# A residual addition on VectorE, one step later in a loop over attention groups

**Profile.** The page is one execution under the profiler, slowest core; times in us unless marked ns, Lnnn a source line. Parts: engine busy times, 40 slices in busy tenths (PEclk is TensorE's granted clock), DMA queues, the critical chain, the costliest instruction groups (busy, mean ns, idle before and its releaser), DMA issues.

```text
span 947.6 us, 14530 instructions
## 1 busy us (share of the span) xinstructions
PE 767.7 (81%) x4843; PEld 390.7 (41%) x4843; DVE 718.0 (76%) x1748; ACT 494.2 (52%) x996; POOL 461.6 (49%) x677
## 2 busy tenths in 40 slices
PE   2649768777752799898898998888999989889887
PEld 1437546454541133343433433434344334343354
DVE  5795896969732988778788787787877877878733
ACT  0333324325201066666666766766666667666663
POOL 5422373453627445545455446455554564555422
PEclk9889979979967589999999999999999999999999
DMA  6100011020131222021020220220201202200002
GB/s 199 33 1 1 1 34 34 1 68 0 34 67 54 47 35 35 2 35 26 10 35 6 31 36 2 34 33 4 35 16 21 36 1 35 35 2 1 2 24 67
DMA packets 26905, 27.79 MB, mean 29 GB/s; under 512 B 3024, under 2 KB 20304, under 8 KB 26704
## 3 DMA queue, kind: packets, MB, share of 16 engines
q1 hardware_dynamic: 26832, 26.87, 14.1%
HBM read 18.08 MB, written 8.39 MB: 28 GB/s over the span
## 4 chain that ended last, share of the span: by engine, by line
PE 54%; DVE 18%; ACT 15%; issue 10%; POOL 3%; DVEq 0%; ACTq 0%; POOLq 0%
PE PC L780 14%; PE PB L755 11%; ACT area L1137 8%; PE PA L744 8%; PE PD L804 4%; PE PD L823 3%; PE PA L625 2%; PE PA L633 2%; ACT area L1087 2%; DVE area L1510 2%; DVE area L1478 2%; DVE PA L1612 2%; PE PA L587 1%; ACT area L1116 1%; PE PD L815 1%
## 5 line engine op out<-in xcount | busy, mean ns | idle before, releaser
L1612 DVE CUSTOM_DVE_ANT_0 PA<-PA,strip 128x896 f32<-128x896 f32 (+7 forms) x512 | 378.0, 782 | 65.7 <-PE PA L744 61.6
L1137 ACT ACTIVATE area<-PB 128x512 f32<-128x512 f32 (+1 forms) x512 | 284.8, 587 | 155.3 <-PE PB L755 154.9
L755 PE MATMUL PB<-area 99*128 99x512 bf16 (+3 forms) x768 | 216.6, 331 | 51.4 <-ACT area L1137 28.8
L744 PE MATMUL PA<-area 96*128 96x512 bf16 (+3 forms) x768 | 201.2, 338 | 30.7 <-DVE area L1612 28.3
L755 PEld LDWEIGHTS PB<-area 99*128 99x128 bf16 x768 | 66.4, 97 | 179.2 <-ACT area L1137 103.3
L1324 POOL TENSOR_SCALAR_AFFINE_SELECT area<-area 128x256 f32<-128x256 f32 x160 | 64.5, 407 | 130.8 <-ACT area L1137 129.5
L780 PE MATMUL PC<-area 128*32 128x512 f32 (+2 forms) x1152 | 126.2, 541 | 0.0
L744 PEld LDWEIGHTS PA<-area 96*128 96x128 bf16 x768 | 70.9, 99 | 100.6 <-DVE area L1612 60.4
L1324 POOL TENSOR_SCALAR_AFFINE_SELECT cossin<-cossin 128x512 f32<-128x512 f32 (+1 forms) x64 | 44.2, 691 | 121.1 <-ACT cossin L1137 121.1
L561 PE MATMUL PC<-ident,area 128*128 128x128 f32 x128 | 22.8, 307 | 68.0 <-DVE area L1510 37.6
L1612 DVE DVE_READ_ACCUMULATOR2_ANT area<- 128x1 f32 x512 | 73.0, 143 | 0.0
(11 more groups left out here) (154 smaller groups left out, 1298.9 us busy)
## 6 DMA issues: line engine op xcount, KB each, us to landing
qparts<-area SPq DMA_DIRECT2D x24, 128.0 KB, 2.4
kparts<-area SPq DMA_DIRECT2D x24, 128.0 KB, 2.4
area<-qparts SPq DMA_DIRECT2D x16, 192.0 KB
area<-kparts SPq DMA_DIRECT2D x16, 192.0 KB
x_all<-in SPq DMA_DIRECT2D x4, 512.0 KB, 4.1
area<-qparts SPq DMA_DIRECT2D x16, 128.0 KB
area<-kparts SPq DMA_DIRECT2D x16, 128.0 KB
out<-area SPq DMA_DIRECT2D x8, 256.0 KB, 2.3
```

Of the source, the lines that this page charges most:

```text
L744: last = mm(PA[:, max_bank(u) + s0 // 512, 0:sw], qst[par][0:KA, j, tb * P:(tb + 1) * P], kst[par][0:KA, j, s0:s0 + sw], start=True, stop= ...
L755: last = mm(PB[:, (BEFORE[k] + p) % 2, h * w:(h + 1) * w], kst[par][0:KM, HP[k] * p + h, s * P:(s + 1) * P], qst[par][0:KM, HP[k] * p + h, ...
L1137: av(probs[k % SLOTS][:, hp * p:hp * (p + 1), off:W], PB[:, (BEFORE[k] + p) % 2, 0:hp * w].rearrange("p (h t) -> p h t", h=hp), ACT.Exp).t ...
L1612: v.tensor_tensor_reduce(scores, scores, strip[:, T - w:T], 1.0, -3.4e38, ALU.add, ALU.max, mx[:, tb // CT, tb % CT, j:j + 1]).then_inc(ma ...
```

**Old kernel.**

- time, median of 3 runs: 949.14 us (948.04 to 951.09)
- the profiled execution: 949.35 us, span 947.6 us
- TensorE matmuls busy: 767.7 us, 81%
- VectorE busy: 718.0 us, 76%
- ScalarE busy: 494.2 us, 52%
- GpSimd busy: 461.6 us, 49%
- down projection's addition, L1665: 6.8 us busy in 16, idle before it 44.5 us, for TensorE L823
- row maxima, L1612: 378.0 us busy, idle before them 65.7 us, 61.6 us of it for TensorE L744
- exponentials into `area`, L1137: 284.8 us busy in 512, idle before them 155.3 us, 154.9 us of it for TensorE L755
- chain that ended last: PE 54%, VectorE 18%, ScalarE 15% of the span

**Task.**

```python
xn = _layernorm(x, axis=-1)
x = x + _L1_attn_ref(xn, ...) + _L1_ffn_ref(xn, ...)

# _L1_attn_ref: RMS norm, q/k/v, rope on q and k, then
scores = einsum('bthd,bshd->bhts', q, k) / sqrt(dh) + causal
weights = softmax(scores)
out = einsum('bhts,bshd->bthd', weights, v).reshape(b, seq, d) @ Wo

# _L1_ffn_ref: every fp4_linear quantizes its input and its weight to FP4, in blocks of 16
gate, y = fp4_linear(x, w_gate), fp4_linear(x, w_up)
return fp4_linear(silu(gate) * y, w_down)
```

**Patch.** In every group but the first, VectorE adds the previous group's down projection to the residual at the start of step 6 and no longer at the start of step 5. Step 5 holds one row maximum and the first four operations (the product with the gate, block maximum, scale, reciprocal) of the quantization of the hidden layer, `fp4_h`. The last group's own addition, after the loop, stays where it is.

```diff
@@ -1683,7 +1683,7 @@
             def dve_group(n, par, first, final):
                 ix = ih = 0
                 for k in range(NS):
-                    if k == 5 and not first:
+                    if k == 6 and not first:
                         add_ffn(n - 1)
                     if k == 8 and not first:
                         norm_o(n - 1, 1)
```

**Predicted.** The prediction took the chain through TensorE and ScalarE to bound the loop over groups, with VectorE not on it in the group read. It added 15 x 2.6 = 39 us to 949.1 us for 988 us, range 975 to 996 us.

**Outcome.** The edit cost 5.5% of the run time.

| | before | after |
|---|---|---|
| time, median (4 runs each) | 948.59 us (947.43 to 951.09) | 1001.35 us (998.95 to 1003.33) |
| ratio, 95% interval | | 1.0551 [1.0515, 1.0588] |
| span of the profiled execution | 947.6 us | 997.9 us |
| mean granted TensorE clock | 0.941 | 0.917 |
| idle of TensorE's matmuls before the transposes L788, for VectorE's L1665 | 0.5 us in 1 | 34.0 us in 15 |

What follows compares the result with a forecast made beforehand.

Steps and rivals of the forecast that it cites:

- the change saves VectorE nothing: Start of step 5 on VectorE: the row maximum still waits for TensorE's scores and begins at about 614.9 as before.
- the transpose which overwrites the same PSUM buffer would begin 2.7 us later: TensorE's transpose after the down projection: waits for the addition until about 618.8, where it began at 616.06.
- nothing of note would be given back behind the wait: Score pieces behind the delayed transpose: at most 0.1 us or so absorbed; VectorE's later slack in the group returns little.
- I count 2.6 us a group: Loss per group with the moved addition: the transpose's 2.7 us delay, less at most 0.1 us or so absorbed.
- the number of groups, fifteen: Loop over groups: fifteen have the moved addition, each losing 2.6 us, 39 us in all.
- The counter-case: Later TensorE waits on ScalarE and VectorE shrink by as much as it lost: 949 us; chance within 0.3%: 0.03.

**Why the prediction was wrong: the wait was right, the clock behind it was left out.**

The kernel became slower by 52.8 us (948.59 to 1001.35 us), because TensorE has to wait 2.55 us longer for the addition in each of 14 groups, and because its granted clock falls to half with that wait for some microseconds. The prediction had 39 us and a range up to 996 us.

- It said that the change saves VectorE nothing, since the row maximum ahead of the addition waits for scores that TensorE issues only after the down projection. That holds: the row maximum begins 2.41 us behind the start of the down projection in both kernels, and VectorE idles 3.12 us in one piece where it idled 2.70 us in two pieces around the addition.
- It said that the addition would stand behind the row maximum and four operations of the quantization, and that the transpose which overwrites the same PSUM buffer would begin 2.7 us later. The transpose begins 2.55 us later, in 14 groups alike. With the addition moved behind the row maximum alone, ahead of the four operations, a group lost 0.27 us and the kernel took 951.22 us; so the four operations are nearly all of the delay.
- It said that nothing of note would be given back behind the wait. That holds too: from the next transpose on to the next down projection a group takes 29.81 us in both kernels, and with products put into the wait, at full clock, the stretch between the two transposes took 4.35 us where it was 4.30 us.
- **The step that failed** is the size of the loss in a group, "I count 2.6 us a group". It is the wait alone and took the work behind the wait at its old speed. A group lost 3.5 to 5.1 us, 3.8 us on average. In the traces the granted clock of TensorE falls from 1.00 to 0.50 around the end of the idle 2.39 us, from 1.27 us before it to 1.51 us behind it, and stays there while TensorE is busy again; in one group 16 products that took 1.92 us took 3.58 us. This costs 0.9 to 1.0 us in ten groups, 1.3 us in one, and 2.0 to 2.6 us in three, 17.9 us in all beside 35.7 us of waiting. It is the clock and not a slow restart: with nine useless products put into the wait, which stayed as long, the clock stayed at 1.00, a group took 2.61 us more than before instead of 3.5 to 5.1 us, and the kernel took 984.41 us instead of 1001.35 us. The Trainium skill's page "TensorE: Matmul & The Clock Gate", in the section "Part 1: The HAM clock gate (the "warmup" mystery)", says that the throttled state is the default and that activity releases it, with 1.2 and 2.4 GHz as the two levels. The traces agree on the two levels, with stretches at 0.50 and at 1.00, and the clock stayed at the upper one where products filled the wait.
- A smaller miss is the number of groups, fifteen: 14 have the wait. In the last one the four operations no longer stand behind the addition, no row maximum is ahead of it, and they fill time in which VectorE idled for the down projection (5.75 us ahead of that addition in the trace of before). A copy that VectorE made right behind the addition is now ahead of it, and TensorE's waits for such copies, 0.68 and 0.20 us ahead of the output projection (L844), are gone; that group is 1.42 us shorter.
- The counter-case, that later waits shrink by as much as TensorE lost, did not come about. ScalarE's idle time ahead of the exponentials grew from 155.3 to 195.6 us and VectorE's ahead of the row maxima from 65.7 to 154.8 us: these two waited longer for TensorE, and TensorE's waits for them hardly shrank, from 28.8 to 24.9 us ahead of the score pieces (L755) and from 28.3 to 28.2 us ahead of the scores for the row maxima (L744).

What is shown: the transpose's wait is the cause. With the transpose four score pieces later and the addition as late as in the change, the kernel took 959.97 us, and the same later transposes with the addition at its old place took 957.96 us, so the place of the addition no longer mattered. A wait of 2.32 us set at the same transpose, without moving the addition, gave 990.32 us and the same fall of the clock. In the changed kernel the clock stayed low for 6.8 us in the three groups in which it fell before the transpose began, and for half as long in the eleven in which it fell behind that. What is not settled is why the fall comes at a different moment in each group, although the wait was the same in all of them; no run was made for that.

**What to carry to other kernels.**

Before an instruction that reads PSUM is moved later in one engine's order, look up who overwrites that buffer next and when: an idle stretch ahead of an instruction isn't free to move if what it delivers is due soon after. A new wait of TensorE of the size seen here, 2.2 to 2.4 us in a stretch that otherwise runs at full clock, should be priced twice, as the wait and as the work behind it at half clock: here 2.55 us and another 0.9 to 2.6 us. Where such a wait can't be avoided, other products of TensorE, useful ones first, are worth putting into it.

**What the runs showed of the hardware.**

An idle stretch of TensorE of 2.16 us (a wait added at the transpose, with the addition at its old place) or 2.39 us (the change) went with a fall of its granted clock to half in every one of the 14 groups. The kernel before, with waits of at most 0.71 us in these groups, kept 1.00 around all its transposes, and so did the two kernels with the later transposes, which have a wait of 0.93 us in each group. The fall is not tied to the moment in which TensorE stops: it came up to 1.27 us before TensorE worked again, and up to 1.51 us after. Most of the low stretch lies on work: in one group 0.99 was granted while TensorE idled, and 0.50 for 6.8 us in which it was busy for 6.75 us. And 126 products whose results are overwritten, put into the wait, made the kernel 17 us faster than the changed one without them.
